# Four weight loads of a four-layer graph network moved from SyncE's DMA queue to ScalarE's

## What was changed

SyncE leaves out the loads of W2, `wv_t`, W10 and W10+1 from its list. ScalarE issues the same four on its own queue as its first instructions. Destinations, sizes and semaphores are the same; all other loads keep their order on SyncE.

```diff
+ACT_LOADS = (("ldw", W2), ("ldwv", 0), ("ldw", W10), ("ldw", W10 + 1))
 ...
             for step, p, lo, hi in in_order(SP_ORDER):
-                steps[step](p, lo, hi)
+                if (step, p) not in ACT_LOADS:
+                    steps[step](p, lo, hi)
 ...
         @block.scalar
         def _(act):
+            act.dma_start(wts[:, W2, :], w[:, W2, :]).then_inc(w_landed[W2], 16)
+            act.dma_start(wv_t_sb[:, :, :], wv_t).then_inc(done["wv_in"], 16)
+            act.dma_start(wts[:, W10, :], w[:, W10, :]).then_inc(w_landed[W10], 16)
+            act.dma_start(wts[:, W10 + 1, :], w[:, W10 + 1, :]).then_inc(w_landed[W10 + 1], 16)
```

## What the kernel has to compute

```python
h = relu(layernorm(x))                         # layer 0
Xw = h @ Wv + bv
e = leaky_relu((Xw @ aw[:d])[None, :] + (Xw @ aw[d:])[:, None] + ab, 0.2)
T = adj * exp(e); T = T / rowsum(T)
x = x + relu(h @ Wk[0] + T @ (h @ Wk[1]) + T @ T @ (h @ Wk[2]) + bk.sum(0))
x = x + relu(concat(h, (adj @ h) / deg) @ W.T)            # layer 1, h = relu(layernorm(x)) again
x = x + relu(D @ (adj + I) @ D @ h @ kernel + bias)       # layer 2
x = x + attention(h, w, a, adj) @ h @ w                   # layer 3, scores by tanh, exp
```

## The kernel as it stood

| | |
|---|---|
| median of 3 runs | 159.77 us (159.71 to 160.3) |
| the profiled execution's own time | 160.19 us |
| span of its slowest core | 158.4 us (cores 157.1 to 158.4) |
| mean granted TensorE clock by core | 0.985 to 1.000 |
| TensorE busy | 93% of the span, fillers included |
| VectorE, ScalarE, GpSimd busy | 72%, 59%, 42% of the span |
| loaded in the first 35 us | 5.65 MB on q1 |

### Its profile

How to read it: one execution, slowest core, us unless ns; L and a number is a source line. 1 busy time by engine, 2 the same in 40 slices (tenths; PEclk the granted TensorE clock), 3 DMA queues, 4 the chain that set the end, 5 groups by cost and what they waited for, 6 DMA issues and landing times. The chain is left out here.

```text
span 158.4 us, 3268 instructions; the slowest of 8 cores (157.1 to 158.4 us)
## 1 busy us (share of the span) xinstructions
PE 147.6 (93%) x908; PEld 131.4 (83%) x908; DVE 113.9 (72%) x429; ACT 93.7 (59%) x216; POOL 66.9 (42%) x131
## 2 busy tenths in 40 slices
PE   7999999999999999999999996999699999949992
PEld 7989889888898888878999985878588998939891
DVE  0347556685994286167576998779789999999793
ACT  3157576496786472476787303956755758367820
POOL 3210060055794864931922506854504271624230
PEclk9999999999999999999999999999999999996998
DMA  4899994000000000000000000000000012002115
GB/s 63 178 271 228 307 240 146 2 0 0 4 2 2 0 0 4 0 0 0 4 2 0 2 0 0 0 4 0 2 0 6 0 66 68 4 0 68 66 66 199
DMA packets 6253, 7.94 MB, mean 50 GB/s; under 512 B 726, under 2 KB 4188, under 8 KB 6236
## 3 DMA queue, kind: packets, MB, share of 16 engines
q1 hardware_dynamic: 6092, 7.62, 17.6%
q10 hardware_dynamic: 144, 0.13, 0.2%
HBM read 5.65 MB, written 2.10 MB: 49 GB/s over the span
## 5 line engine op out<-in xcount | busy, mean ns | idle before, releaser
L391 POOL TENSOR_TENSOR rstd<-var_eps,minus_half 128x2 f32<-128x2 f32 (+1 forms) x34 | 23.2, 684 | 57.2 <-DVE var_eps L640 55.9
L469 ACT ACTIVATE h_of<-xs,shift,rstd 128x256 f32<-128x256 f32 x48 | 26.1, 596 | 13.7 <-DVE shift L645 13.3
L629 DVE BATCH_NORM_STATS2 stats<-xs 128x6 f32<-128x256 f32 x64 | 23.3, 411 | 7.3 <-DMA xs<-in_x 7.3
L810 PE MATMUL banks<-wts_hi,agg_hi 128*128 128x256 f32 x64 | 19.1, 299 | 0.3 <-DVE agg_lo L700 0.3
L810 PE MATMUL banks<-wts_hi,agg_lo 128*128 128x256 f32 x64 | 18.2, 285 | 0.0
L810 PE MATMUL banks<-wts_lo,agg_hi 128*128 128x256 f32 x64 | 18.2, 284 | 0.0
L645 DVE SCALAR_TENSOR_TENSOR shift<-moments,rstd 128x2 f32<-128x2 f32 (+1 forms) x26 | 8.6, 333 | 9.1 <-POOL rstd L391 9.0
L810 PE MATMUL banks<-wts_hi,h0t_hi 128*128 128x512 f32 x32 | 13.4, 418 | 0.0
L810 PE MATMUL banks<-wts_hi,h2t_hi 128*128 128x512 f32 x32 | 13.0, 407 | 0.0
L810 PEld LDWEIGHTS banks<-wts_hi,agg_hi 128*128 128x128 f32 x64 | 12.3, 192 | 0.8 <-issue 0.5
L558 ACT CAST agg_hi<-banks 128x512 fp32r<-128x512 f32 (+1 forms) x17 | 9.3, 557 | 6.3 <-issue 3.7
(11 more groups left out here) (106 smaller groups left out, 400.0 us busy)
## 6 DMA issues: line engine op xcount, KB each, us to landing
xs<-in_x SPq DMA_DIRECT2D x7, 256.0 KB, 7.1
wts<-in_w SPq DMA_DIRECT2D x7, 256.0 KB, 8.0
out<-xs SPq DMA_DIRECT2D x7, 256.0 KB, 2.1
adj_sb<-in_adj SPq DMA_DIRECT2D x8, 128.0 KB, 7.1
xs<-in_x SPq DMA_DIRECT2D x2, 128.0 KB, 3.0
wv_t_sb<-in_wv_t SPq DMA_DIRECT2D x1, 256.0 KB, 7.1
w_att_t_sb<-in_w_att_t SPq DMA_DIRECT2D x1, 256.0 KB, 7.2
gcn_bias_row<-in_b_gcn SPq DMA_DIRECT2D x1, 128.0 KB, 6.8
```

What stands on the lines that cost most here:

```text
L391: pool.tensor_tensor(rstd[:, s, p, lo:hi], var_eps[:, s, p, lo:hi], minus_half[:, 0:hi - lo], ALU.pow)\
L469: last = act.activation(h_of[s][:, p % RING, b, :], xs[:, p, b, :], ACT.Relu, bias=shift[:, s, p, b:b + 1], scale=scale[:, p, b:b + 1])
L629: last = dve.bn_stats(stats[:, s, p, b, :], xs[:, p, b, :])
L810: last = pe.matmul(dst, left[:, c, b, :], right(c), start=(first and c == 0 and i == 0), stop=(closes and c == chunks - 1 and i == 2), ski ...
```

## Forecast, written ahead of the run

The prediction took the kernel to be bound at the start by x, not by weights. Its terms, -0 for issue and +1.2 us for the later x of pair 1, summed to 161.0 us, range 159.5 to 162.4.

## On the chip

Run time went up by 2.4%.

The changed kernel took 164.22 us (median of 4 runs, 162.95 to 164.82), the kernel before 160.04 us beside it (159.71 to 160.72). The ratio is 1.0245, with a 95% interval of 1.0167 to 1.0323: slower, by about 4 us. The profiled execution took 164.74 us; its spans by core go from 158.1 to 163.0 us, where those of the kernel before lay between 157.1 and 158.4.

A forecast was written before the change was run, and what follows sets the result against it.

The forecast's parts named there:

- the sign: Whole kernel: the change makes it slower, chance 0.61, against 0.3 for the same and 0.09 for faster.
- x and not weights bounds the start: Start, up to the first product at 13.09 us: the chain waits for x of pair 1, no row for a weight.
- the idle time of 2.34 us that the prediction read: Start: VectorE idle 2.34 us until x of pair 1 let its statistics start at 8.78 us.
- the issues are free on ScalarE: Start of ScalarE: four added issues, about 1.7 us, cost nothing, as it still waited 2.68 us before 9.63.
- a later first product is carried to the end: After the first product: TensorE is busy 93% of the span, so a delay is carried mostly to the end.
- a second queue brings no bandwidth: DMA, 6 to 8 us: engines already 93% busy at 149 GB/s, so a second queue brings only another order.
- The delay of x of pair 1, priced at 1.2 us: Start: with queues sharing evenly, x of pair 1 lands at 10.0 us instead of 8.8, +1.2 us.
- The later x of pair 0, taken to stay hidden behind the wait for pair 1: Start: half 1 of pair 0 and the first turn (8.33 us before) come later, but hidden, adding nothing.
- TensorE's clock, a term that the sum left at nothing: TensorE: no clock term in the forecast; its sum held only -0 for issue and +1.2 for x.

## Looking back

### Why the prediction had the sign but not the size

The main cause: the four weight loads, 1 MB, were asked for in between and ahead of the first 512 KB of x, on which TensorE's first product depends, and x landed later: the second half of pair 0 at 8.9 us instead of 4.7 and pair 1 at 11.1 instead of 7.1, averaged over the cores. TensorE, which had waited for x on one core only (0.31 us), now waited 0.7 to 2.0 us ahead of its first turn on seven, and its first product came 3.4 us later on average. That this order is enough for the loss, without a second queue, is shown: with all loads on SyncE's one queue but in the changed order the kernel took 164.2 us (ratio 1.024, interval 1.0181 to 1.0299). That the early issue matters, and not the use of ScalarE's queue, is shown by the landing: with the same four loads on ScalarE's queue but issued behind x, at 2.4 to 2.9 us, x of pair 1 landed at 7.0 us. The ratio of that kernel, 1.0039 (0.9988 to 1.009), isn't firm. How much of the delay of x in the changed kernel is order alone, and how much the way in which two busy queues share, stays open (below).

Point by point:

- **That x and not weights bounds the start: right of weights, and of x only just on the core that was read.** No product up to the first one with W2 waited for a weight, before or after. But the idle time of 2.34 us that the prediction read was VectorE's. TensorE took graph 1's turn at 10.46 us out of its own fillers, with h of graph 1 ready for 0.2 us, and on the four cores where x of pair 1 was there by 5.8 us the fillers bound the start with x far ahead. So a later x first had to use up that reserve, which is small on the slowest core and some microseconds on others.
- **That the issues are free on ScalarE: right.** They ended at 2.64 us, and ScalarE then still idled 6.88 us until h of graph 0.
- **That a later first product is carried to the end: right.** From the first product to the end of the span it was 145.3 us before and 144.9 after on the slowest cores, and 144.4 to 146.0 over the eight cores of both.
- **That a second queue brings no bandwidth: right for where it was read.** From 6 to 8 us the engines were 93% and 95% busy and moved 149 and 154 GB/s on the slowest cores, and 231 and 223 GB/s in the mean of eight. The Trainium skill ("DMA: Bandwidth & Descriptors", section "Issuing engines are not separate DMA queues") says that transfers started by different engines run on the same 16 DMA engines and interleave, and that a second issuer only saves issue time; by that section the trace agrees: each load of x on SyncE's queue landed 0.2 to 1.2 us from the weight that ScalarE had issued next to it, on core 0 at 7.6 and 7.8, 9.6 and 10.1, 11.2 and 11.6 us.
- **The delay of x of pair 1, priced at 1.2 us: the step that failed.** The prediction took the two queues to share evenly, so 512 KB of weights to be moved ahead of it. ScalarE needs 0.45 us for an issue, as SyncE does, so by the time x of pair 1 was asked for (2.17 us) 768 KB of weights had been asked for and the last 256 KB followed at 2.19. On the slowest cores the bytes moved until it landed are, from the rate by stretch, about 1.1 MB at 8.8 us before and 2.1 MB at 11.8 us after: 1.0 MB more. The delay was 3.0 us on the slowest cores and 4.0 us on average. The average is the larger because in the kernel before four cores had x of pair 1 by 5.3 to 5.8 us, and the prediction read only the slowest core, whose 8.8 us looked like the rule.
- **The later x of pair 0, taken to stay hidden behind the wait for pair 1: hidden on some cores, not on others.** Its halves landed at 6.7 and 8.9 us on average instead of 3.9 and 4.7. VectorE computes the shift of graph 0 only behind the statistics of graph 1, so the first turn went from 8.33 to 11.58 us on the slowest core and a fixed number of fillers ran behind it. On that core graph 1's turn still waited 0.39 us for its h, so pair 1 set it; on core 1 (span 161.1 us) it did not wait, so there pair 0 and the fillers set it. With x of pair 0 loaded as one piece in the changed kernel, x of pair 1 came 2.1 us sooner and the kernel was no faster (ratio 1.0243): on its slowest core this piece came at 8.97 us, and graph 1's turn at 13.57 us, 1.4 us after its h was ready.
- **TensorE's clock, a term that the sum left at nothing: 2.2 us on the slowest core.** TensorE idled 1.53 us for the small vectors, 1.70 us ahead of the first turn and 0.39 us ahead of the second. The granted clock was 0.50 from 14 to 20 us, which is 1.2 of 2.4 GHz. From graph 1's turn to the first product it took 4.84 us there and 2.66 us before; on core 0 of the same execution, at full clock, 2.64 us. The sum for the slowest core closes with it: graph 1's turn is 2.8 us later (10.46 to 13.28), the low clock adds 2.2, the rest of the span takes 0.4 less, and the span grew by 4.6 us. Four more filler products ahead of the first turn brought the ratio to 1.0172 (1.0116 to 1.0228), which overlaps 1.0245 (1.0167 to 1.0323); that keeping TensorE busy would give part of it back is therefore likely, not shown. What set the clock off is not shown: core 4 idled 2.0 us ahead of its first turn and ran its score in 0.95 us.
- **The slowest of eight.** Before, the spans differed by 1.3 us, after by 4.9 us. The mean span grew by 3.2 us, the longest by 4.6. A change that makes landings vary pays through the maximum.

What stays open: how exactly two queues share at the moment when both have work. Turns by row and order of issue both fit the changed kernel, the run with pair 0 in one piece, the run with halved weight loads and the run with the late weights, as no run held the issues fixed and changed only the rows. Order also leaves a part unexplained: from its issue, x of pair 1 took 4.9 us to land before, 6.3 with all loads on one queue in the changed order, and 8.9 in the changed kernel. Nor do the bytes ahead decide a landing alone: in the kernel before, on one queue and with the same 512 KB up to it, x of pair 1 landed at 8.8 us on core 2, when about 1.1 MB had been moved, and at 5.3 on core 3, when 0.6 MB had.

### What to carry over

Before moving loads to another queue "because that queue is idle", write down in one list, by time of issue and over all queues, what has been asked for ahead of the transfer that ends the first wait, and add up the bytes; a second issuer makes that list fill faster, and here 1 MB put among and ahead of 512 KB cost 4 us. Then ask of the engine that ends the chain, not only of the one that is fed first, whether it waits at all, and for how long: that is the reserve that a delay has to use up. Read the landings on all cores, not on the slowest only, since a front that looks bound at 8.8 us on one core is at 5.3 on another and the change can take that away from it. And where a fixed number of fillers keeps TensorE busy until the data come, a delay of the data can also cost the clock (2.2 us here on one core): price it.

### What was not expected of the hardware

- The busy share of the DMA engines says little of what they move: it was 89% to 103% from 4 to 12 us on the slowest core after the change, but they moved 154 GB/s in one stretch of 2 us and 357 in another.
- The column of the granted clock can print 1.00 where the clock is low. On the slowest core with one queue in the changed order it does so from 14 to 16 us, where the score took 1.71 us and not 0.95:

```profile
14.00:16.00 2.00, 2.00 (x12) 2.00 (x11) 1.06 (x3) 0.95 (x2) 0.00 (x0) 1.00 0.92 261
```

- So also at the start of the kernel before, on its slowest core: eight filler products' records from 8.76 us took 1.92 us, six from 10.76 us took 0.83 us, that is 0.24 and 0.14 us each, under one and the same 1.00. The durations of equal products tell the clock where the column doesn't. The Trainium skill ("TensorE: Matmul & The Clock Gate", section "Seeing it yourself") warns that the clock's trace events were seen to be unreliable on trn2; by that section these two traces agree.
